# Gather stage of a graph layer: sixteen place registers loaded per step, a semaphore per tile, additions ahead of the picks

**Profiler page.** One profiled execution on the slowest core, in us unless ns is written; L12 is line 12 of the kernel. 1 busy time (PEld: TensorE's weight loads), 2 busy tenths in 40 slices (PEclk: granted clock), 3 DMA queues, 4 the chain that ended last, 5 costly groups with the idle time before them and its releaser, 6 DMA issues. The chain is left out here.

```text
span 4368.5 us, 89183 instructions
## 1 busy us (share of the span) xinstructions
PE 3515.6 (80%) x20196; PEld 2554.3 (58%) x20196; DVE 3034.9 (69%) x7704; ACT 1525.7 (35%) x4675; POOL 2697.6 (62%) x2419
## 2 busy tenths in 40 slices
PE   7677777397288888888888888888887599999995
PEld 7354554275144444444444666666665489999885
DVE  8899999688266666666665666666665755555666
ACT  2455555266111111111100333333332345555442
POOL 0388888200177777777777777777776055555553
PEclk9677778555599999999977999999998799999998
DMA  2011111254444444444433544445448312222466
GB/s 78 3 3 3 3 3 3 77 170 148 146 126 124 124 125 124 125 125 123 126 112 108 151 149 148 152 148 153 148 148 115 108 64 70 67 69 70 157 221 211
DMA packets 297687, 472.65 MB, mean 108 GB/s; under 512 B 97284, under 2 KB 195851, under 8 KB 297615
## 3 DMA queue, kind: packets, MB, share of 16 engines
q0 software_dynamic: 140544, 273.69, 24.8%
q1 hardware_dynamic: 149919, 194.16, 13.2%
q10 hardware_dynamic: 7154, 3.99, 0.3%
HBM read 350.37 MB, written 123.69 MB: 109 GB/s over the span
## 5 line engine op out<-in xcount | busy, mean ns | idle before, releaser
L1492 POOL DMA_INDIRECT rows<-table,idx x1664 | 1681.7, 1011 | 511.3 <-issue 310.8
L1932 PE MATMUL ps_seg<-rows,pick 128*128 128x256 f32 x3328 | 1065.9, 426 | 353.3 <-DMA rows<-table,idx 228.6
L1767 DVE TENSOR_TENSOR acc<-acc,ps_seg 128x256 f32 x1664 | 697.4, 419 | 703.0 <-PE ps_seg L1932 574.8
L1932 PEld LDWEIGHTS ps_seg<-rows,pick 128*128 128x128 f32 x3328 | 578.6, 198 | 762.4 <-DVE acc L1767 251.1
L771 POOL DMA_INDIRECT records<-sort_rec,sort_addr x280 | 527.7, 1885 | 266.9 <-DVE sort_rec L874 164.0
L1611 DVE TENSOR_SCALAR pick<-iota_row,loc,ewt 128x128 f32<-128x128 f32 x1680 | 518.2, 360 | 21.3 <-DVE loc L1607 20.4
L2370 POOL DMA_INDIRECT y_rows<-arena,idx x212 | 250.6, 1182 | 291.3 <-DVE arena L2417 257.6
L2502 PE MATMUL ps_h<-arena,up_now 128*128 128x128 f32 x3392 | 418.3, 277 | 0.0
L2486 PE MATMUL ps_y<-down_now,arena 128*128 128x256 f32 x1696 | 401.8, 380 | 0.0
L2502 PEld LDWEIGHTS ps_h<-arena,up_now 128*128 128x128 f32 x3392 | 398.8, 193 | 2.1 <-issue 0.3
L926 PE MATMUL ps_out<-acc 128*128 128x240 bf16 x1568 | 279.4, 362 | 144.1 <-DVE acc L860 144.0
(11 more groups left out here) (386 smaller groups left out, 5356.6 us busy)
## 6 DMA issues: line engine op xcount, KB each, us to landing
rows<-table,idx POOLq DMA_INDIRECT x1664, 2.8
acc<-y_rows SPq DMA_DIRECT2D x28, 640.0 KB, 6.8
rows_x<-in_x SPq DMA_DIRECT2D x100, 128.0 KB
xn<-xn_dram SPq DMA_DIRECT2D x100, 128.0 KB, 2.2
xn_dram<-acc SPq DMA_DIRECT2D x98, 128.0 KB
skip_dram<-rows_skip SPq DMA_DIRECT2D x98, 128.0 KB, 1.8
table<-acc SPq DMA_DIRECT2D x98, 128.0 KB
xT_dram<-xT SPq DMA_DIRECT2D x98, 128.0 KB
```

What stands on the lines that cost most here:

```text
L1492: pool.indirect_dma_start(out=rows[:, t, :], out_offset=None, in_=k.table, in_offset=bass.IndirectOffsetOnAxis(idx[:, h, t:t + 1], 0), bou ...
L1767: dve.tensor_tensor(here, here, sums(u).unsqueeze(1), ALU.add).then_inc(added, 1)
L1932: pe.matmul(sums(t), pick[:, h, t, :], rows[:, t, :], start=True, stop=True).then_inc(seg_done, 1)
```

**Old kernel.**

| what | value |
|---|---|
| median of 3 executions | 4372.75 us (4369.05 to 4373.53) |
| the profiled execution | 4370.46 us, its span 4368.5 us |
| GpSimd busy | 2697.6 us (62%) |
| VectorE busy | 3034.9 us (69%) |
| TensorE busy | 3515.6 us (80%) |
| gathers of the gather stage (line 1492) | 1664, mean 1011 ns, 511.3 us idle before them |
| additions to `acc` (line 1767) | 1664, mean 419 ns, 703.0 us idle before them |
| picks (line 1611) | 1680, 518.2 us busy |

**Reference program.**

```python
xn = _layernorm(x, axis=-1)
# inside _L0_gnn_ref
norm = dinv[row_sl] * ew_sl * dinv[col_sl]
xw = h6_all @ W
msgs = xw[col_sl] * norm[:, None]
h7 = jax.ops.segment_sum(msgs, row_sl, num_segments=N) + b
h = jax.nn.relu(h7 @ W1 + b1)
out = h @ W2 + b2
...
x = x + _L0_gnn_ref(xn, ...) + _L0_mix_ref(xn[None], ...)[0]
x = x + _L0_ffn_ref(_layernorm(x, axis=-1)[None], ...)[0]
```

**Modification.** Setup no longer packs a word per step. It counts, for each step and tile, the place of the tile's block in `acc` and stores 16 integers a step; in the gather stage VectorE loads 16 registers at the start of a step and does no register arithmetic per tile. The running semaphore counts `pick_done`, `seg_done` and `added` become 16 semaphores each, one per tile of a step, waited on with the number of the step. In each pair of tiles VectorE adds first and makes the next step's two picks last. On GpSimd the register with the upper bound of the gather is set once, outside the loop, and the first two steps stand ahead of the loop. The buffer `B` shares the space of `mixT`.

```diff
@@ -367,11 +364,11 @@
                 sp.wait_ge(total_done, 1)
                 sp.dma_start(s.counts[0:2, :, :], k.place_dram).then_inc(place_in, 16)
 
-                sp.wait_ge(words_ready, 1)
-                sp.dma_start(k.words_dram, word_i[0:STEPS, :]).then_inc(words_out, 16)
-                sp.wait_ge(words_out, 16)
-                sp.dma_start(k.words[:, :], k.words_dram.rearrange("b o -> o b")).then_inc(words_in, 16)
-                sp.wait_ge(words_in, 16)
+                sp.wait_ge(places_ready, 1)
+                sp.dma_start(k.places_dram, places_i[0:STEPS, :]).then_inc(places_out, 16)
+                sp.wait_ge(places_out, 16)
+                sp.dma_start(k.places[:, :], k.places_dram.rearrange("(o b) t -> o (b t)", o=1)).then_inc(places_in, 16)
+                sp.wait_ge(places_in, 16)
...
@@ -583,23 +580,11 @@
                 dve.wait_ge(offs, 33)
                 for t in range(STEP_TILES):
                     if t >= 2:
-                        dve.wait_ge(word_step, t - 1)
+                        dve.wait_ge(tiles_begun, t - 1)
                     dve.tensor_scalar(step_hits[:, t % 2, :], k.tile_row[:, 0:BLOCKS], step_tile[:, t:t + 1], 0.0, ALU.is_le,
-                                      ALU.add, accum_out=begun[:, t:t + 1]).then_inc(word_step, 1)
-                for t in range(1, STEP_TILES):
-                    dve.memset(pow2[:, t:t + 1], float(1 << (t - 1))).then_inc(word_step, 1)
-                dve.memset(pow2[:, 0:1], float(1 << STEP_TILES)).then_inc(word_step, 1)
-                n = 2 * STEP_TILES
-                dve.wait_ge(word_step, n)
-
-                dve.tensor_tensor(grows[:, 1:], begun[:, 1:], begun[:, 0:STEP_TILES - 1], ALU.subtract).then_inc(word_step, 1)
-                dve.tensor_scalar(grows[:, 0:1], begun[:, 0:1], -1.0, None, ALU.add).then_inc(word_step, 1)
-                dve.wait_ge(word_step, n + 2)
-                dve.tensor_tensor(begun[:, :], grows[:, :], pow2[:, :], ALU.mult).then_inc(word_step, 1)
-                dve.wait_ge(word_step, n + 3)
-                dve.tensor_reduce(word_f[:, :], begun[:, :], AX.X, ALU.add).then_inc(word_step, 1)
-                dve.wait_ge(word_step, n + 4)
-                dve.tensor_copy(word_i[:, :], word_f[:, :]).then_inc(words_ready, 1)
+                                      ALU.add, accum_out=begun[:, t:t + 1]).then_inc(tiles_begun, 1)
+                dve.wait_ge(tiles_begun, STEP_TILES)
+                dve.tensor_scalar(places_i[:, :], begun[:, :], float(D), -float(D), ALU.mult, ALU.add).then_inc(places_ready, 1)
...
-        B = sb("B", [P, DC, D])
+        B = mixT
...
@@ -1368,8 +1353,11 @@
         in_xT = [k.sem(f"xT_in{u}") for u in range(2)]
         in_skip = [k.sem(f"skip_in{u}") for u in range(2)]
         rows_out, x1_out, consts_in = k.sem("rows_out"), k.sem("x1_out"), k.sem("consts_in")
-        (idx_done, loci_done, loc_done, ewt_done, pick_done, seg_done, added, gather_held) = (
-            k.sem(name) for name in "idx_done loci_done loc_done ewt_done pick_done seg_done added gather_held".split())
+        picked = [k.sem(f"tile_picked{t}") for t in range(STEP_TILES)]
+        summed_up = [k.sem(f"tile_summed{t}") for t in range(STEP_TILES)]
+        added = [k.sem(f"tile_added{t}") for t in range(STEP_TILES)]
+        (idx_done, loci_done, loc_done, ewt_done, gather_held) = (
+            k.sem(name) for name in "idx_done loci_done loc_done ewt_done gather_held".split())
...
-        CREDIT, ADDED_CREDIT = STEP_TILES, 2 * RING
+        IN_RING = 2 * RING
+        ALL_TILES = STEP_TILES - 1
+        acc_row = k.acc[:, :, :].rearrange("p t d -> p (t d)")
...
@@ -1482,17 +1472,24 @@
                 for h in range(HEADS_PER_CHUNK):
                     part_of = slice(h * HEADC, (h + 1) * HEADC)
                     pool.memset(headmask[part_of, part_of], 1.0 / N_NODES).then_inc(mask_made, 1)
-                with pool.Fori(0, STEPS // 2) as i:
+                last_node = pool.to_reg(NODES - 1)
+
+                def gather_step(n, h):
+                    pool.wait_ge(idx_done, n + 1)
+                    for t in range(STEP_TILES):
+
+                        start_after(pool, summed_up[t], n)
+                        pool.sem_inc(gather_held, 1)
+                        pool.indirect_dma_start(
+                            out=rows[:, t, :], out_offset=None, in_=k.table,
+                            in_offset=bass.IndirectOffsetOnAxis(idx[:, h, t:t + 1], 0),
+                            bounds_check=last_node, oob_is_err=False).then_inc(got[t], 16)
+
+                for h in range(2):
+                    gather_step(h, h)
+                with pool.Fori(1, STEPS // 2) as i:
                     for h in range(2):
-                        pool.wait_ge(idx_done, 2 * i + h + 1)
-                        for t in range(STEP_TILES):
-
-                            pool.wait_ge(seg_done, (2 * i + h) * STEP_TILES + t + 1)
-                            pool.sem_inc(gather_held, 1)
-                            pool.indirect_dma_start(
-                                out=rows[:, t, :], out_offset=None, in_=k.table,
-                                in_offset=bass.IndirectOffsetOnAxis(idx[:, h, t:t + 1], 0),
-                                bounds_check=NODES - 1, oob_is_err=False).then_inc(got[t], 16)
+                        gather_step(2 * i + h, h)
...
-                    act.wait_ge(added, n * STEP_TILES + ADDED_CREDIT)
+                    act.wait_ge(added[ALL_TILES], n)
...
@@ -1609,11 +1606,14 @@
                 def make_pick(h, t):
 
                     dve.tensor_scalar(pick[:, h, t, :], k.iota_row[:, :], loc[:, h, t:t + 1], ewt[:, h, t:t + 1],
-                                      ALU.is_equal, ALU.mult).then_inc(pick_done, 1)
-
-                def block_register(value):
-                    return nc.s_assert_within(dve.snap(dve.to_reg(value)), 0, BLOCKS - 1,
-                                              skip_runtime_bounds_check_because="a tile's block is counted among BLOCKS")
+                                      ALU.is_equal, ALU.mult).then_inc(picked[t], 1)
+
+                def places_of(n):
+
+                    _, places = nc.values_load_multi_w_load_instructions(
+                        k.places[0:1, bass.ds(n * STEP_TILES, STEP_TILES)], engines=[dve.engine], min_val=0,
+                        max_val=(BLOCKS - 1) * D, skip_runtime_bounds_check_because="a tile's block is counted among BLOCKS")
+                    return places
...
-                dve.sem_inc(added, ADDED_CREDIT)
...
@@ -1744,27 +1743,26 @@
                         for t in range(STEP_TILES):
                             beside(t, h, base, turn)
                         return
-                    word = dve.value_load(k.words[0:1, bass.ds(n, 1)])
-                    first = n * STEP_TILES
-
-                    dve.wait_ge(seg_done, first + CREDIT)
+                    places = places_of(n)
+
+                    start_after(dve, summed_up[ALL_TILES], n)
                     unpack(1 - h, n + 1)
                     dve.wait_ge(loc_done, n + 2)
-                    blk = block_register(word >> STEP_TILES)
                     for t in range(STEP_TILES):
-                        make_pick(1 - h, t)
                         half, at = t // SLOT, t % SLOT
                         if t % 2 == 0:
                             continue
 
-                        dve.wait_ge(seg_done, first + t + 1 + CREDIT)
+                        dve.wait_ge(summed_up[t], n + 1)
                         for u in (t - 1, t):
                             if u > 0:
-                                blk = block_register(blk + ((word >> (u - 1)) & 1))
-
-                            dve.wait_ge(added, first + u + ADDED_CREDIT)
-                            here = k.acc[:, bass.ds(blk, 1), :]
-                            dve.tensor_tensor(here, here, sums(u).unsqueeze(1), ALU.add).then_inc(added, 1)
+                                dve.wait_ge(added[u - 1], n + 1)
+                            else:
+                                start_after(dve, added[ALL_TILES], n)
+                            here = acc_row[:, bass.ds(places[u], D)]
+                            dve.tensor_tensor(here, here, sums(u), ALU.add).then_inc(added[u], 1)
+                        make_pick(1 - h, t - 1)
+                        make_pick(1 - h, t)
...
-                pe.sem_inc(seg_done, CREDIT)
...
@@ -1922,14 +1919,15 @@
                         for t in range(STEP_TILES):
                             beside(t, h, base, turns)
                         return
-                    first = n * STEP_TILES
                     for t in range(STEP_TILES):
                         pe.wait_ge(got[t], 16 * (n + 1))
-                        pe.wait_ge(pick_done, first + t + 1)
+                        pe.wait_ge(picked[t], n + 1)
                         if t % 2 == 0:
-
-                            pe.wait_ge(added, first + t + 2 - 2 * RING + ADDED_CREDIT)
```

(15 more changed lines are left out.)

**After the run.** New time over old: 1.0018, so close to no change.

The changed kernel takes 4381.09 us (median of 28 runs, 4375.48 to 4386.81) against 4372.68 us for the kernel before (28 runs, 4366.79 to 4379.16): a ratio of 1.0018, with a 95% interval of 1.0012 to 1.0024. It is slower by about 8 us, a small loss but one clear of the noise. The profiled execution took 4380.93 us, its span is 4379.1 us.

The account below looks back on a forecast made before the run. GpSimd, issuing 1664 gathers of 128 rows, was taken to bound the gather stage. From 4372.75 us, 0 for that stage and 1 us for setup were subtracted, giving about 4371.5 us, range 4355 to 4382 us.

Parts of the forecast that it names:

- The step that failed: Gather stage: each tile costs 1.01 us of gather and 0.30 us of gap, about 1.31 us, whatever other engines do.
- the 0 for the gather stage: Gather stage: the change neither adds nor saves time there, a term of 0 us in the sum.
- Room on VectorE: Gather stage: VectorE idles 5.3 us in a 21 us step, so fifteen more register loads, 4.6 us in series, fit.
- late picks: Gather stage: adding first moves picks by a pair of tiles, harmless because they are used a whole step later.
- GpSimd's gap: Between gathers: the 0.30 us gap is not made of the 29 ns bounds-register move, which lies under the gather before.
- The faster outcome of 4325 us: Gather stage: if the gap did contain the bounds-register move, 1664 x 29 ns = 48 us would go.
- Setup: Before the gather stage: VectorE's chain from powers of two to packed word gives way to one operation, saving about 1 us.

**Why the prediction was right or wrong.**

The prediction was 4371.5 us, made of nothing for the gather stage and 1 us of gain for setup, with 0.76 on a difference of at most 0.2%. The time came to 4381.09 us against 4372.68 us: within 0.2%, but on the slower side. In the two profiled executions the gather stage took 9.7 us more (2201.8 against 2192.1 us) and began 6.3 us earlier.

**The main cause: the new order of VectorE's work puts the scaling of keys and values over the starts of the gathers.** With only the order changed in the kernel before, the time rose by 17 us (ratio 1.0039). With only the order undone, the changed kernel ran at 0.9985 of the kernel before instead of 1.0018. The carrier is one operation, the multiplication of a 128x512 tile by a broadcast tile, both in SBUF, 0.68 us long and done 98 times: a gather that starts in its first 0.5 us is held until about 0.12 us ahead of its end. The kernel before had 24 held gathers for 4.6 us, the changed kernel 40 for 12.7 us, the order alone 61 for 21.0 us. With that operation written with one tensor input, 0.48 us long, additions first and the old order ran at 1.0001 and 0.9998 of the kernel before, and the changed kernel, additions still first, at 0.9978. Whether the shorter time, the second input or its place against the gathers makes the two-input form dear was not separated.

**The step that failed** is the claim that a tile costs 1.31 us "whatever VectorE and TensorE do beside it", because GpSimd "never really waits for anyone"; from it came the 0 for the gather stage. It was read from waits ahead of the gathers, and those are indeed 0.3 us at most, before and after. The hold is inside the gather's own duration, where no list of waits shows it: the 1664 gathers took 1691.6 us instead of 1681.7 us, with the gaps between them unchanged. The trace of before had a hint of it, as the gathers ran 1002 to 1452 ns about a median of 1006 ns. The prediction took the mean of 1.01 us as a constant and did not ask what made the long ones.

**Room on VectorE: right, by a number that was too high.** Fifteen more register loads were put at 4.6 us more a step. The sixteen registers come by one load of 1.10 us, 0.8 us more than before, and VectorE's idle time for TensorE barely moved (529.7 us against 540.7 us). That late picks do no harm of their own fits too: with the one-input scaling the two orders lay 0.4 us apart, though a few us would not stand out there.

**GpSimd's gap: right.** The move that set the gather's upper bound each time, 29 ns, is gone, and the idle time before the gathers stayed at 510.9 us (511.3 before), so the gap was not made of it. The faster outcome of 4325 us that it would have given did not come.

**Setup: right in sign, mis-sized.** About 1 us was forecast, from VectorE's shorter chain. That chain was not on the path: the store was issued 5.5 us after its end. What was on the path is the store of one 4-byte word from each of 104 partitions, 6.5 us, which became a store of sixteen words in 2.0 us, and the transfer behind it, whose wait fell from 2.7 to 1.1 us; the first gather starts 6.3 us earlier.

By the times of the runs the sum reads: all but the order gives 6.6 us (the changed kernel with the old order, 0.9985), and the order costs 14 us on top of it (from 0.9985 to 1.0018); 8 us slower remain. The traces explain less. Between the two profiled executions, 10.6 us apart, setup gives 6.3 us and the gather stage costs 9.7 us; the other 7.3 us lie behind the last gather, in a part that ran from 1001.9 to 1019.5 us over eight traces, and what made them stays open. Why the order alone holds 61 gathers and the changed kernel 40 was not traced either. Moving the scaling ahead of the picks, meant to shift it by half a beat of the gathers, left 25 held gathers for 8.7 us and the ratio at 1.0015.

**What to carry to other kernels.**

When an engine sets the pace, look at the spread of its own instructions' durations as well as at its waits: a median of 1006 ns with a maximum of 1452 ns asks for what holds the long ones from inside. For the gathers here it was mostly a 0.68 us VectorE operation on SBUF, and then even a reordering on an engine with room to spare has a price. Count which operations are under way at the starts of the gathers, in both orders, before calling such a change free.

**What the runs showed of the hardware that was not expected.**

- A gather that starts in the first 0.5 us of a 0.68 us VectorE multiplication of two SBUF tiles ends 0.88 us (0.87 to 0.92, 171 held gathers) after the end of that multiplication, whatever the overlap; a gather that was already running was at most 0.08 us longer than usual (353 cases).
- The one-input form of the operation, 0.48 us long, held gathers in the same way: those held ended 0.87 to 0.91 us after its end (54 cases in three traces). It held 23 for 4.1 us in the changed kernel, 28 for 4.5 us in the kernel before with additions first, and 3 for 0.5 us with the old order. The 18 that began in its first 0.05 us were not held.
- The other way round, 61 of the 294 one-input operations in these three traces took 0.51 to 0.74 us. Each had begun 0.50 to 0.73 us into a running gather, and ended 0.22 to 0.30 us after it. None of the 150 two-input ones that began 0.50 us or more into a running gather took over 0.69 us.
- The picks held gathers too, by little: of those that began under a pick 59 were over 0.02 us longer before and 82 after, none by more than 0.1 us.
- Storing 4 bytes from each of 104 partitions took 6.1 to 7.4 us in four traces, up to the issue that waited for it, 64 bytes from each 2.0 to 2.1 us in four others.
- One register load of sixteen values took 1.10 us, one of a single value 0.306 us.
